# A group's decay tile times its gram: one VectorE instruction of 2048 columns in place of two of 1024

## The chip, the cores and the metric

One Trainium2 chip; the program runs on all 8 of its cores, and each core works on 128 of the 1024 tokens. The metric is the device time of the slowest core, in microseconds (us). Three executions of the kernel before were timed.

## The reference, cut to what matters

The layer is a state-space mixer (128 heads of 64 channels in 8 groups of 16 heads) whose output is multiplied by the SiLU of a feed-forward network, with a residual. The part that the change touches, in the reference's words:

```
Gm = jnp.einsum('bcihn,bcjhn->bhcij', C, B)
Y_diag = jnp.einsum('bhcij,bcjhd->bcihd', Gm * L, xs)
...
y = y * jax.nn.silu(gate)
...
x = x + s * g
```

B and C, and with them `Gm`, belong to a group; the decay `L` belongs to a head. So `Gm * L` of one group is 16 tiles of 128 x 128, each a head's decay times the same gram: 2048 columns on 128 partitions.

## The kernel before, in words

The kernel treats the own 128 tokens of a core as one chunk, and the 128 before them as a second one that enters through a low-rank form. The work runs in 18 steps over 16 units; a unit is half a group, 8 heads or 512 channels. Units 2g and 2g+1 make group g. Each engine has its own instruction list, written out by hand with semaphores, and each works through its list in order. In step s the engines project unit a = s, transpose and scale the values of unit b = s-1 and multiply them by the decays, and finish unit c = s-2.

All projection weights are float32 in HBM. SyncE's queue loads them (`w_raw`), ScalarE makes a rounded high part (`w_hi`, L402), GpSimd subtracts it to get the low part (`w_lo`, L317), and TensorE multiplies with both. GpSimd does about 13 such subtractions for a group, of 128 x 1024 each, in the order of the steps.

The feed-forward network is spread over the steps, one item in each: items 0 to 7 project (groups 0 to 3), items 8 to 15 finish it (groups 4 to 7). In every even step that carries an odd projection item, VectorE multiplies two tiles in SBUF, `ffn_up` and `ffn_silu` (L720). That happens four times.

The decay tile of a group lies in SBUF as `decay` (in the code `lm[g % 2]`), written by ScalarE (L444, L450). The function `grams` puts the masked gram into `gram_own` (`gm`, in SBUF). Then `decayed_gram(u)` (L630) multiplies the 8 tiles of unit u by it, in place.

In the odd step that belongs to group g, VectorE does `x_dt_prev` (L636), `decayed_gram(2g)`, the feed-forward item (L714, L724), `x_dt_own` (L641), a convolution block (L615, six instructions), `skip` (L647) and `add_group` (L704). In the following step it begins with `decayed_gram(2g+1)`, and goes on to unit 2g: `scale_prev` (L652), `add_own` (L660), `add_prev` (L667) and `gated` (L673). In step 16, the last before the tail, `decayed_gram(15)` stands behind `gated` instead. TensorE's `from_own(u)` (L976, 16 matmuls over 8 heads) reads the multiplied decays of unit u and `x_dt_own`; it waits for both. After it TensorE projects the next step's `bc` and first `x` block (L895), and then transposes `y` of unit 2g (`y_transposes`, L947), for which it waits for `gated`. The transposed `y` goes to ScalarE (`y_high`, L429), and behind that stands ScalarE's next `w_hi`.

Of the kernel before, what the change touches and what calls it, by code (L numbers as in the profile page):

```python
# [29 lines left out]
P = 128  # L30
NCORES = 8
NB, SEQ, HID = 4, 256, 512
OWN = SEQ * NB // NCORES
# [5 lines left out]
HPG = NH // G  # L39
# [9 lines left out]
HPU = UW // HD  # L49
# [46 lines left out]
def block_of(u, p):  # L96

    return BLOCKS * (u // 2) + 1 + 2 * (u % 2) + p


def after(engine, sem, value):

    if value > 0:
        engine.wait_ge(sem, value)


def build(nc, x_in, w_items, prev_flag, conv_w, conv_b, dt_bias, a_log, d_in, norm_w,
          gate_t, up_t, down_t, gate_s, up_s, down_s, out):
    with ExitStack() as keep:
        def sb(name, shape, dt=F32):  # L110
            return keep.enter_context(nc.sbuf_tensor(name, shape, dt))
# [4 lines left out]
        def sem(name):  # L116
            return keep.enter_context(nc.semaphore(name))
# [23 lines left out]
        lm = [sb(f"decay{n}", [P, HPG, OWN]) for n in range(2)]  # L141
# [7 lines left out]
        gp, gm = sb("gram_prev", [P, OWN]), sb("gram_own", [P, OWN])  # L149
# [41 lines left out]
        xt_mm, gram_mm, gram_done, m_done = sem("x_transposed"), sem("gram_mm"), sem("gram_done"), sem("m_done")  # L191
# [60 lines left out]
        with nc.Block() as block:  # L252
# [345 lines left out]
            def _(dve):  # L598
# [8 lines left out]
                def conv(m):  # L607

                    dve.wait_ge(tap0, 2 * (m + 1))
                    for s in range(1, TAPS):  # L610
                        for t, (src, dst, col) in enumerate(block_parts(m)):
                            if s > 1:
                                dve.wait_ge(taps, 6 * m + 2 * (s - 2) + t + 1)
                            n = dst.shape[1]
                            dve.scalar_tensor_tensor(dst[:, s:], src[:, 0:n - s], cw[:, col, TAPS - 1 - s:TAPS - s],  # L615
                                                     dst[:, s:], ALU.mult, ALU.add).then_inc(taps, 1)

                def grams(g):
                    dve.wait_ge(gram_mm, g + 1)
                    after(dve, yp_mm, 2 * g)  # L620
                    after(dve, m_done, 2 * g)
                    dve.tensor_copy(gp[:, :], pbc[:, 0:OWN])
                    dve.tensor_tensor(gm[:, :], pbc[:, OWN:2 * OWN], mask[:, :], ALU.mult).then_inc(gram_done, 1)

                def decayed_gram(u):
                    g = u // 2
                    part = lm[g % 2][:, u % 2 * HPU:(u % 2 + 1) * HPU, :]
                    dve.wait_ge(decay, g + 1)
                    dve.wait_ge(gram_done, g + 1)
                    dve.tensor_tensor(part, part, gm[:, :].unsqueeze(1).broadcast_to([P, HPU, OWN]),  # L630
                                      ALU.mult).then_inc(m_done, 1)

                def x_dt_prev(u):
                    dve.wait_ge(xt_mm, 2 * u + 1)
                    after(dve, yp_mm, u)
                    dve.tensor_tensor(by_head(xsp[:, :]), by_head(pt[:, :]), heads(dprev, u), ALU.mult).then_inc(xsp_done, 1)  # L636

                def x_dt_own(u):
                    dve.wait_ge(xt_mm, 2 * u + 2)
                    after(dve, yo_mm, u)  # L640
                    dve.tensor_tensor(by_head(xso[:, :]), by_head(pt[:, :]), heads(dt[:, 1, :], u),  # L641
                                      ALU.mult).then_inc(xso_done, 1)

                def skip(u):
                    after(dve, y_sum, u)
                    dve.wait_ge(xt_mm, 2 * u + 2)
                    dve.tensor_tensor(by_head(dx[:, :]), by_head(pt[:, :]), heads(d_row, u), ALU.mult).then_inc(dx_done, 1)  # L647

                def scale_prev(u):

                    dve.wait_ge(yp_mm, u + 1)
                    dve.tensor_tensor(by_head(pyp[:, :]), by_head(pyp[:, :]), heads(ecum, u), ALU.mult).then_inc(y_scaled, 1)  # L652

                def add_own(u):

                    dve.wait_ge(yo_mm, u + 1)
                    dve.wait_ge(dx_done, u + 1)
                    after(dve, yt_mm, u - 1)
                    after(dve, sq_done, u - 1)
                    dve.tensor_tensor(y[u % 2][:, :], pyo[:, :], dx[:, :], ALU.add).then_inc(y_sum, 1)  # L660

                def add_prev(u):

                    dst = y[u % 2][:, :]
                    dve.wait_ge(y_scaled, u + 1)
                    dve.wait_ge(y_sum, u + 1)
                    dve.tensor_tensor(dst, pyp[:, :], dst, ALU.add).then_inc(y_whole, 1)  # L667

                def gated(u):
                    dst = y[u % 2][:, :]  # L670
                    dve.wait_ge(y_whole, u + 1)
                    dve.wait_ge(gate_silu, u + 1)
                    dve.tensor_tensor(dst, pg[:, :], dst, ALU.mult).then_inc(y_done, 1)  # L673

                def y_low(u):
                    dve.wait_ge(yh_done, u + 1)
                    for t in range(UT):
                        at = u * UT + t
                        last = dve.scalar_tensor_tensor(yl[:, t, :], pt[:, t * P:(t + 1) * P], nw[:, at:at + 1],  # L679
                                                        yh[:, t, :].bitcast(F32), ALU.mult, ALU.subtract)  # L680
                    last.then_inc(yl_done, 1)
# [123 lines left out]
                for s in range(1, UNITS):  # L805
                    a, b, c = s, s - 1, s - 2
                    if s % 2 == 0:
                        decayed_gram(b)
                        scale_prev(c)
                        add_own(c)  # L810
                        add_prev(c)
                        gated(c)
                        y_low(c)
                        conv(BLOCKS * (a // 2))
                        x_dt_prev(b)
                        conv(block_of(a, 0))
                        x_dt_own(b)
                        conv(block_of(a, 1))
                        skip(b)
                        ffn(s - FFN_FROM)  # L820
                    else:
                        if c >= 0:
                            scale_prev(c)
                            add_own(c)
                            add_prev(c)
                            gated(c)
                        conv(block_of(a, 0))
                        grams(b // 2)
                        if c >= 0:
                            y_low(c)  # L830
                        if c >= 1:
                            y_variance(c // 2)
                        x_dt_prev(b)
                        if s == 1:
                            decayed_gram(0)
                        if s > 1:
                            decayed_gram(b)
                        ffn(s - FFN_FROM)
                        x_dt_own(b)
                        conv(block_of(a, 1))  # L840
                        skip(b)
                        if c >= 1:
                            add_group(c // 2)

                s, b, c = UNITS, UNITS - 1, UNITS - 2
# [1 line left out]
                add_own(c)  # L847
                add_prev(c)
                gated(c)
                decayed_gram(b)  # L850
                y_low(c)
                x_dt_prev(b)
                x_dt_own(b)
# [15 lines left out]
            def _(pe):  # L869
# [97 lines left out]

                def from_own(u):
                    pe.wait_ge(xso_done, u + 1)
                    pe.wait_ge(m_done, u + 1)  # L970
                    if u == 0:
                        pe.wait_ge(rows_done, 1)
                    after(pe, y_sum, u)
                    for h in range(HPU):
                        hs = slice(h * HD, (h + 1) * HD)
                        last = pe.matmul(pyo[:, hs], lm[u // 2 % 2][:, u % 2 * HPU + h, :], xso[:, hs],  # L976
                                         start=True, stop=True)
                    last.then_inc(yo_mm, 1)
# [65 lines left out]
                for s in range(1, UNITS):  # L1044
                    a, b, c = s, s - 1, s - 2
# [27 lines left out]
                s, b, c = UNITS, UNITS - 1, UNITS - 2  # L1073
# [4 lines left out]
                x_transposes(b, own)  # L1078
                from_prev(b)
                from_own(b)  # L1080
                put_out(c)

# [81 lines left out]
```

## Time and profile before

| what | value |
|---|---|
| time, median of 3 executions | 382.8 us (382.42 to 383.63) |
| span of the profiled execution, slowest core (core 7) | 380.2 us |
| spans of the other cores | 369.6 to 379.2 us |
| TensorE busy | 318.5 us (84% of the span) |
| VectorE busy | 279.8 us (74%) |
| ScalarE busy | 276.4 us (73%) |
| GpSimd busy | 266.5 us (70%) |
| the 16 instructions of L630 together | 33.8 us on VectorE |

The profiled execution's own device time is not recorded beside its span. The median of the timed ones is 2.6 us above the span, and this is taken for what lies around it. The span runs from the first to the last instruction of the core. Busy shares are means over the whole span; its stretches differ, so the rows below are taken stretch by stretch. An engine's instructions may overlap by some 0.07 us in the records, as the next one starts while the last one ends.

### The profile page before, as it was taken

To read this page: it belongs to the slowest core of one execution; us is meant where nothing else is said; L and a number is where in the kernel's file an instruction comes from. 1 tells how busy PE (TensorE), PEld (TensorE's weight loads), DVE (VectorE), ACT (ScalarE), POOL (GpSimd) and SP (SyncE) were. 2 spreads that over 40 slices of the span, in tenths; PEclk is the share of its full clock that TensorE was granted. 3 is DMA by queue.
4 is the path that set the end of the run, shared out by engine and by line. 5 is a ranking of instruction groups with operands and counts; after the bars stand their busy time and mean duration, and the time that the engine had idled before them with its cause. 6 is when DMAs were issued, how large, how long until landed. Compare 5 with 4: busy or idle time off the path is not lost.

```text
span 380.2 us, 7145 instructions; the slowest of 8 cores (369.6 to 380.2 us)
## 1 busy us (share of the span) xinstructions
PE 318.5 (84%) x1990; PEld 281.3 (74%) x1990; DVE 279.8 (74%) x517; ACT 276.4 (73%) x508; POOL 266.5 (70%) x133
## 2 busy tenths in 40 slices
PE   0557978995999599994999869999999989997674
PEld 0457957794898589994898758988798878885553
DVE  2435484798968979599777979596969696869563
ACT  0528599984988379791988659797979798977310
POOL 3007149990999629993699909995999599959800
PEclk9988899998999879997999969999999999999697
DMA  5984975998259934889249943778478836740000
GB/s 87 296 160 160 313 287 168 265 290 346 101 150 359 307 159 144 251 240 400 95 165 317 306 195 111 242 259 303 139 229 274 308 136 214 240 156 2 1 1 28
DMA packets 20918, 77.97 MB, mean 205 GB/s; under 512 B 2832, under 2 KB 4368, under 8 KB 19472
## 3 DMA queue, kind: packets, MB, share of 16 engines
q1 hardware_dynamic: 17856, 65.81, 52.3%
q0 software_dynamic: 1728, 11.01, 8.6%
q10 hardware_dynamic: 1296, 0.70, 1.5%
q8 instruction: 17, 0.28, 0.3%
q14 instruction: 21, 0.17, 0.2%
HBM read 77.18 MB, written 0.33 MB: 204 GB/s over the span
## 4 chain that ended last, share of the span: by engine, by line
PE 37%; issue 18%; ACT 15%; DMA 12%; DVE 11%; POOL 3%; SPq 2%; DVEq 1%; ACTq 0%; POOLq 0%
PE p_g L912 9%; DMA w_raw<-in_w_items 7%; PE p_o L926 7%; PE p_x L895 7%; ACT w_hi L402 5%; PE p_y_own L976 3%; POOL w_lo L317 3%; PE p_bc L895 3%; DVE x_conv L615 3%; DMA ffn_w<-in_up_t 3%; PE p_t L947 2%; PE p_t L940 2%; DMA decay<-cum_rows_dram 2%; PE p_bc L994 2%; SPq L259 2%
## 5 line engine op out<-in xcount | busy, mean ns | idle before, releaser
L317 POOL TENSOR_TENSOR w_lo<-w_raw,w_hi 128x1024 fp32r<-128x1024 f32 x101 | 253.6, 2538 | 88.1 <-ACT w_hi L402 87.8
L402 ACT ACTIVATE w_hi<-w_raw 128x1024 fp32r<-128x1024 f32 (+1 forms) x105 | 106.6, 1051 | 9.2 <-DMA w_raw<-in_w_items 9.2
L615 DVE SCALAR_TENSOR_TENSOR x_conv<-p_x,conv_cols,x_conv 128x255 f32<-128x255 f32 (+2 forms) x192 | 77.5, 472 | 11.1 <-ACT x_conv L413 10.6
L895 PE MATMUL p_x<-xn_hi,w_hi 128*128 128x256 f32 x256 | 74.8, 292 | 2.5 <-DVE x_conv L615 2.5
L895 PE MATMUL p_x<-xn_lo,w_hi 128*128 128x256 f32 x256 | 73.7, 288 | 0.0
L895 PE MATMUL p_x<-xn_hi,w_lo 128*128 128x256 f32 x256 | 73.5, 287 | 0.0
L429 ACT ACTIVATE y_hi<-p_t,norm_w_cols 128x128 fp32r<-128x128 f32 x64 | 18.3, 367 | 55.6 <-PE p_t L947 55.6
L895 PEld LDWEIGHTS p_x<-xn_hi,w_hi 128*128 128x128 f32 x256 | 50.3, 197 | 3.1 <-issue 2.8
L895 PEld LDWEIGHTS p_x<-xn_lo,w_hi 128*128 128x128 f32 x256 | 50.3, 197 | 0.3
L895 PEld LDWEIGHTS p_x<-xn_hi,w_lo 128*128 128x128 f32 x256 | 50.3, 196 | 0.0
L444 ACT ACTIVATE decay<-decay,cum 128x128 f32<-128x128 f32 x128 | 38.3, 395 | 3.8 <-DMA decay<-cum_rows_dram 3.8
L413 ACT ACTIVATE x_conv<-p_x,conv_bias,conv_cols 128x256 f32<-128x256 f32 x64 | 32.6, 565 | 7.8 <-PE p_x L895 7.7
L976 PEld LDWEIGHTS p_y_own<-x_dt_own,decay 128*128 128x128 f32 x256 | 30.6, 191 | 8.2 <-issue 7.8
L679 DVE SCALAR_TENSOR_TENSOR y_lo<-p_t,norm_w_cols,y_hi 128x128 fp32r<-128x128 f32 x64 | 18.0, 343 | 24.9 <-ACT y_hi L429 24.9
L630 DVE TENSOR_TENSOR decay<-decay,gram_own 128x1024 f32<-128x1024 f32 x16 | 33.8, 2115 | 0.4 <-ACT decay L450 0.4
L976 PE MATMUL p_y_own<-x_dt_own,decay 128*128 128x64 f32 x256 | 30.7, 273 | 1.9 <-DVE x_dt_own L641 1.7
L947 PE MATMUL p_t<-ident,y 128*128 128x128 f32 x64 | 12.2, 323 | 23.6 <-DVE y L673 23.4
L912 PE MATMUL p_g<-w_hi,xn_hi 128*128 128x512 f32 x64 | 29.6, 463 | 1.4 <-POOL w_lo L317 1.4
L720 DVE TENSOR_TENSOR ffn_hidden<-ffn_up,ffn_silu 128x448 f32<-128x448 f32 x4 | 29.6, 7409 | 0.7 <-DVE ffn_up L717 0.7
L926 PE MATMUL p_o<-w_hi,y_hi 128*128 128x512 f32 x64 | 27.0, 422 | 2.9 <-DVE y_lo L679 2.9
L947 PEld LDWEIGHTS p_t<-ident,y 128*128 128x128 f32 x64 | 8.5, 165 | 25.6 <-issue 25.5
L912 PE MATMUL p_g<-w_hi,xn_lo 128*128 128x512 f32 x64 | 27.2, 425 | 0.0
(125 smaller groups left out, 645.7 us busy)
## 6 DMA issues: line engine op xcount, KB each, us to landing
w_raw<-in_w_items SPq DMA_DIRECT2D x104, 512.0 KB, 6.0
decay<-cum_rows_dram SPq DMA_DIRECT2D x8, 1024.0 KB, 8.2
ffn_w<-in_gate_t POOLq DMA_DIRECT2D x4, 896.0 KB, 11.9
ffn_w<-in_up_t POOLq DMA_DIRECT2D x4, 896.0 KB, 8.9
ffn_w<-in_down_t POOLq DMA_DIRECT2D x3, 1024.0 KB, 9.0
ffn_scale<-in_gate_s SPq DMA_DIRECT2D x4, 224.0 KB, 11.1
ffn_scale<-in_up_s SPq DMA_DIRECT2D x4, 224.0 KB, 7.3
x_tok<-in_x SPq DMA_DIRECT2D x2, 256.0 KB, 3.9
```

Source lines behind the costliest of these rows:

```text
L317: pool.tensor_tensor(wlo[n % NSPLIT][:, cs], raw[n % NRAW][:, cs], whi[n % NSPLIT][:, cs].bitcast(F32), ALU.subtract).then_inc(lo_pool, 1)
L402: act.activation(whi[n % NSPLIT][:, cs], raw[n % NRAW][:, cs], ACT.Copy).then_inc(w_hi_done, 1)
L413: act.activation(dst, src, ACT.Identity, scale=cw[:, col, TAPS - 1:TAPS], bias=cb[:, col:col + 1]).then_inc(tap0, 1)
L444: last = act.activation(lm[g % 2][:, h, :], lm[g % 2][:, h, :], ACT.Relu, bias=cum[:, at:at + 1], scale=-1.0)
L615: dve.scalar_tensor_tensor(dst[:, s:], src[:, 0:n - s], cw[:, col, TAPS - 1 - s:TAPS - s], dst[:, s:], ALU.mult, ALU.add).then_inc(taps, 1)
L630: dve.tensor_tensor(part, part, gm[:, :].unsqueeze(1).broadcast_to([P, HPU, OWN]), ALU.mult).then_inc(m_done, 1)
L720: dve.tensor_tensor(hidden[:, j * FC:(j + 1) * FC], up[:, :], hsg[:, :], ALU.mult).then_inc(f_hid, 1)
L895: last = pe.matmul(bank[:, t * T:t * T + n], w[:, ks], a[:, k, T - n:T], start=k == 0 and m == 0, stop=k == KH - 1 and m == 2)
L912: last = pe.matmul(pg[:, :], a[:, k, own], w[:, ws], start=k == 0 and m == 0, stop=k == KH - 1 and m == 2)
L926: last = pe.matmul(po[:, :], a[:, t, :], w[:, ws], start=u % 2 == 0 and t == 0 and m == 0, stop=u % 2 == 1 and t == UT - 1 and m == 2)
L947: last = pe.transpose(pt[:, t * P:(t + 1) * P], y[u % 2][:, t * P:(t + 1) * P], ident[:, :])
L976: last = pe.matmul(pyo[:, hs], lm[u // 2 % 2][:, u % 2 * HPU + h, :], xso[:, hs], start=True, stop=True)
```

## The change

`decayed_gram` takes a group instead of a unit and multiplies all 16 tiles in one instruction. It stands where the first of the two stood, in the odd step; the second place is empty, in the loop and in step 16. The semaphore `m_done` counts groups instead of units, and TensorE's `from_own` and VectorE's `grams` wait for the matching number.

```diff
                 def grams(g):
                     dve.wait_ge(gram_mm, g + 1)
                     after(dve, yp_mm, 2 * g)
-                    after(dve, m_done, 2 * g)
+                    after(dve, m_done, g)
...
-                def decayed_gram(u):
-                    g = u // 2
-                    part = lm[g % 2][:, u % 2 * HPU:(u % 2 + 1) * HPU, :]
+                def decayed_gram(g):
+
+                    both = lm[g % 2][:, :, :]
                     dve.wait_ge(decay, g + 1)
                     dve.wait_ge(gram_done, g + 1)
-                    dve.tensor_tensor(part, part, gm[:, :].unsqueeze(1).broadcast_to([P, HPU, OWN]),
+                    dve.tensor_tensor(both, both, gm[:, :].unsqueeze(1).broadcast_to([P, HPG, OWN]),
                                       ALU.mult).then_inc(m_done, 1)
...
                     if s % 2 == 0:
-                        decayed_gram(b)
                         scale_prev(c)
...
                         x_dt_prev(b)
-                        if s == 1:
-                            decayed_gram(0)
-                        if s > 1:
-                            decayed_gram(b)
+                        decayed_gram(b // 2)
                         ffn(s - FFN_FROM)
...
                 gated(c)
-                decayed_gram(b)
                 y_low(c)
...
                 def from_own(u):
                     pe.wait_ge(xso_done, u + 1)
-                    pe.wait_ge(m_done, u + 1)
+                    pe.wait_ge(m_done, u // 2 + 1)
```

The instruction lists of TensorE, ScalarE, GpSimd and SyncE keep their order. On VectorE, in the odd step of a late group, the instruction between the two scalings of the transposed values becomes twice as wide (`decay` is the decay tile, `hidden_lo` the feed-forward item):

```order
 L688 TENSOR_SCALAR y_var_eps<-y_var 128x1
 L636 TENSOR_TENSOR x_dt_prev<-p_t,dt_prev 128x512
-L630 TENSOR_TENSOR decay<-decay,gram_own 128x1024
+L630 TENSOR_TENSOR decay<-decay,gram_own 128x2048
 L724 TENSOR_TENSOR hidden_lo<-p_bc,hidden_hi 128x512
 L641 TENSOR_TENSOR x_dt_own<-p_t,dt 128x512
```

So `x_dt_own` now stands behind all 2048 columns. Where that odd step ends and the even one begins, on the same engine, the second instruction is gone (`mixer_out` is `add_group`, `p_y_prev` is `scale_prev`):

```order
 L647 TENSOR_TENSOR d_x<-p_t,d_row 128x512
 L704 SCALAR_TENSOR_TENSOR mixer_out<-p_o,y_rstd,mixer_out 128x512
-L630 TENSOR_TENSOR decay<-decay,gram_own 128x1024
 L652 TENSOR_TENSOR p_y_prev<-p_y_prev,exp_cum 128x512
 L660 TENSOR_TENSOR y<-p_y_own,d_x 128x512
```

The work on `y` follows `add_group` directly. In step 16, still on VectorE, the instruction that goes stood behind `gated` (L673), whose result TensorE transposes:

```order
 L667 TENSOR_TENSOR y<-p_y_prev,y 128x512
 L673 TENSOR_TENSOR y<-p_g,y 128x512
-L630 TENSOR_TENSOR decay<-decay,gram_own 128x1024
 L679 SCALAR_TENSOR_TENSOR y_lo<-p_t,norm_w_cols,y_hi 128x128 x4
 L636 TENSOR_TENSOR x_dt_prev<-p_t,dt_prev 128x512
```

There nothing ahead of `gated` is removed.

## Rows read from the trace of the kernel before

**Rows 1.** VectorE's groups by shape: busy us, mean ns | idle before.

```profile
L630 DVE TENSOR_TENSOR decay<-decay,gram_own 128x1024 f32<-128x1024 f32 x16 | 33.8, 2115 | 0.4 <-ACT decay L450 0.4
L720 DVE TENSOR_TENSOR ffn_hidden<-ffn_up,ffn_silu 128x448 f32<-128x448 f32 x4 | 29.6, 7409 | 0.7 <-DVE ffn_up L717 0.7
...
L604 DVE TENSOR_TENSOR w_lo<-w_raw,w_hi 128x1024 fp32r<-128x1024 f32 x3 | 3.7, 1225 | 3.5 <-ACT w_hi L402 3.5
...
L604 DVE TENSOR_TENSOR w_lo<-w_raw,w_hi 128x512 fp32r<-128x512 f32 x1 | 0.7, 692 | 4.0 <-ACT w_hi L402 4.0
```

**Rows 2.** Stretches: length, then busy of PE, PEld, DVE, ACT, POOL; PEclk, DMA, GB/s.

```profile
96.40:140.50 44.10, 38.91 (x249) 35.03 (x249) 36.85 (x63) 33.77 (x64) 34.43 (x17) 0.92 0.70 232
...
266.20:304.50 38.30, 36.73 (x244) 32.36 (x244) 30.08 (x62) 33.75 (x63) 33.78 (x16) 1.00 0.70 237
...
42.00:89.00 47.00, 38.84 (x264) 34.14 (x262) 33.35 (x58) 40.77 (x76) 32.87 (x15) 1.00 0.85 274
...
350.00:354.00 4.00, 0.79 (x4) 0.31 (x2) 3.72 (x7) 1.49 (x2) 4.00 (x3) 0.81 0.01 2
```

**Rows 3.** GpSimd's timeline, group 2: start, us, instruction, count [idle before].

```profile
139.76 5.75 POOL L317 TENSOR_TENSOR w_lo<-w_raw,w_hi 128x1024 fp32r<-128x1024 f32 x2 [9.63 <-ACT w_hi L402]
...
146.02 8.10 POOL L317 TENSOR_TENSOR w_lo<-w_raw,w_hi 128x1024 fp32r<-128x1024 f32 x3
...
159.99 14.14 POOL L317 TENSOR_TENSOR w_lo<-w_raw,w_hi 128x1024 fp32r<-128x1024 f32 x6
183.77 2.41 POOL L317 TENSOR_TENSOR w_lo<-w_raw,w_hi 128x1024 fp32r<-128x1024 f32 x1 [9.63 <-ACT w_hi L402]
```

**Rows 4.** Waits of TensorE: us in total, times, longest us.

```profile
PE p_t L947 <- DVE y L673: 23.4, 6, 5.2
...
PE p_bc L994 <- DVE gram_own L623: 1.8, 1, 1.8
...
PE p_g L912 <- POOL w_lo L317: 1.4, 2, 0.7
```

**Rows 5.** VectorE's timeline in group 2.

```profile
140.52 2.73 DVE L630 TENSOR_TENSOR decay<-decay,gram_own 128x1024 f32<-128x1024 f32 x1
...
143.71 0.68 DVE L641 TENSOR_TENSOR x_dt_own<-p_t,dt 128x512 f32<-128x512 f32 x1
...
147.90 1.59 DVE L630 TENSOR_TENSOR decay<-decay,gram_own 128x1024 f32<-128x1024 f32 x1
...
167.05 7.58 DVE L720 TENSOR_TENSOR ffn_hidden<-ffn_up,ffn_silu 128x448 f32<-128x448 f32 x1 [0.17 <-DVE ffn_up L717]
```

**Rows 6.** VectorE's timeline in groups 4, 5 and 7.

```profile
231.72 0.68 DVE L641 TENSOR_TENSOR x_dt_own<-p_t,dt 128x512 f32<-128x512 f32 x1
...
266.23 3.35 DVE L630 TENSOR_TENSOR decay<-decay,gram_own 128x1024 f32<-128x1024 f32 x1
...
270.11 0.67 DVE L641 TENSOR_TENSOR x_dt_own<-p_t,dt 128x512 f32<-128x512 f32 x1
...
274.31 1.49 DVE L630 TENSOR_TENSOR decay<-decay,gram_own 128x1024 f32<-128x1024 f32 x1
...
346.81 0.68 DVE L641 TENSOR_TENSOR x_dt_own<-p_t,dt 128x512 f32<-128x512 f32 x1
...
353.24 0.69 DVE L673 TENSOR_TENSOR y<-p_g,y 128x512 f32<-128x512 f32 x1 [0.17 <-DVE y L667]
```

**Rows 7.** TensorE's timeline where it meets VectorE, groups 4 to 7.

```profile
233.19 1.89 PE L976 MATMUL p_y_own<-x_dt_own,decay 128*128 128x64 f32 x16
...
271.14 1.97 PE L976 MATMUL p_y_own<-x_dt_own,decay 128*128 128x64 f32 x16 [0.43 <-DVE x_dt_own L641]
...
317.57 0.63 PE L947 MATMUL p_t<-ident,y 128*128 128x128 f32 x4 [0.49 <-DVE y L673]
...
347.84 1.97 PE L976 MATMUL p_y_own<-x_dt_own,decay 128*128 128x64 f32 x16 [0.17 <-issue]
...
354.19 1.08 PE L947 MATMUL p_t<-ident,y 128*128 128x128 f32 x4 [3.40 <-DVE y L673]
```

## The prediction, made before the changed kernel ran

> **What bounds the kernel now.** I read the stretches of the eight groups first, then who ends the waits of TensorE, then single timelines; the page's chain of waits alone misleads here, since it books 18% of the span as "issue". Two regimes appear [rows 2]. A group with a feed-forward projection (0 to 3) takes 44.1 us, a later one (5, 6) 38.3. In a late group TensorE is busy for 36.7 of 38.3 us: it is the bound, and what it waits counts. In an early one it is busy for 38.9 of 44.1, at a granted clock of 0.92, and idles about 5 us in one place: of the 23.4 us it waited for `y` in six places, four are in groups 0 to 3 [rows 4].
>
> What makes `y` late there is L720: 448 columns for which VectorE takes 7.4 us [rows 1]. Its data are quick (512 columns of two SBUF inputs take 0.69 us undisturbed [rows 1]); it ends at 174.63, just after a run of six GpSimd subtractions that started at 159.99 and ended at 174.13 [rows 3, 5]. GpSimd then stands for 9.63 us, until `y`, its transposes, ScalarE's `y_high` and the next `w_hi` are through, and starts again at 183.77 [rows 3]. From 139.76 on it had no such gap. So an early group lasts as long as GpSimd's run plus 9.63 us. TensorE has 5 us to spare there.
>
> L630 meets GpSimd too. Alone, 1024 columns cost 1.23 us [rows 1]; in group 2 its two instructions took 2.73 and 1.59 us [rows 5]. Six undisturbed subtractions take 14.14 us, 2.36 each; the two around the first L630 take 5.75, the three around the second 8.10, so each L630 holds GpSimd up for 1.03 us as well [rows 3].
>
> **The change, part by part.**
>
> *The wide instruction.* No row shows 2048 columns. From 512 to 1024 columns two-input instructions go from 692 to 1225 ns, 1.04 ns a column, with 0.16 us fixed [rows 1]. So 1024 more columns cost 1.07 us; a full second instruction, 1.23 us, bounds it from above, and I know of nothing in the rows that makes it less than 1.0. I take 1.07. The wait for GpSimd ahead of it stays, since what releases it is unchanged.
>
> *The instruction that goes.* VectorE saves 1.49 to 1.59 us behind `add_group` [rows 5, 6], so it comes to `y` about 0.42 us earlier than now (1.49 less 1.07). That is worth something only where TensorE waits for `y` in an even step. The six waits are the four of the early groups, which stand in odd steps behind L720, one of 0.49 us at 317.57 (group 6), and one of 3.40 at 354.19 (step 16) [rows 4, 7].
>
> *What comes later.* Behind the wide instruction stand the feed-forward item, `x_dt_own`, a convolution block, `skip` and `add_group`; all start 1.07 us later. TensorE's `from_own` waits for `x_dt_own`. Where it now follows at once, it starts 0.36 us behind that instruction's end (270.78 to 271.14) [rows 6, 7]. The convolution block feeds a ScalarE instruction and a projection of the next step, neither of which TensorE waits for there [rows 4]. The feed-forward item frees a bank that TensorE needs only after `from_own`. No DMA is moved; SyncE's loads that wait for a low part behind the wide instruction are issued 1.07 us later, twice in a group, seven items ahead of their use.
>
> *Groups 0 to 3.* GpSimd is held once for 1.03 + 1.07 = 2.10 us in place of twice 1.03, so its run ends 0.05 us later: 0.2 us over four groups. The delay of `from_own` is hidden by the 5 us that TensorE has to spare; without that cover it would cost up to 1.07 each, as below. In group 0 TensorE waits 1.4 us for GpSimd's low parts shortly after [rows 4], which covers it too.
>
> *Group 4.* `x_dt_own` ends at 232.40, 1.07 later at 233.47, and `from_own` follows 0.36 behind, at 233.83 in place of 233.19 [rows 6, 7]: 0.64 us.
>
> *Group 5.* `from_own` already waits 0.43 us for `x_dt_own` [rows 7]: the whole 1.07. Nothing gives it back: TensorE did not wait for `y` in the next step, and ScalarE there waits for TensorE.
>
> *Group 6.* The same 1.07, less the 0.49 us for which TensorE waits for `y` at 317.57 and no longer would, since it arrives later and `y` sooner: 0.58.
>
> *Group 7.* `from_own` follows `x_dt_own` by 0.35 us (347.49 to 347.84); in step 16 TensorE waits 3.40 us for `gated`, which ends at 353.93 at the end of an unbroken VectorE list [rows 6, 7]. The instruction that goes stood behind `gated`, so nothing is saved ahead of it: 1.07, into the tail.
>
> Sum: 0.2 + 0.64 + 1.07 + 0.58 + 1.07 = 3.56 us on the profiled span of 380.2, 383.8. With the 2.6 us between that span and the median of 382.8, **386.4 us**. A difference of 0.3% (1.15 us) is about what a measurement of this kernel can tell from none.
>
> **Weighed against a rule.** By the rows a merged pair saves VectorE 0.16 us of fixed time, but the engine's time is not what ends the groups [rows 1, 2]. The Trainium skill, page "VectorE: DVE Perf Modes", section "Rules for kernel authors", advises to minimize the count of operations. By that rule alone the eight merges would pay, an estimated 1.3 us if the page's fixed cost of about 150 cycles (section "Side-by-side") is saved eight times: 381.5 us. The trace agrees on the fixed cost (0.16 us from the two widths) and not on where it counts.
>
> **The rivals.**
>
> *VectorE's list decides (faster).* If the end of an even step's `y` work, not `x_dt_own`, set the pace, each group would gain the 0.42 us, 8 x 0.42 = 3.4 us: 379.4. It decides where TensorE waits for `y` in even steps by more than the 1.07 us that `from_own` loses. For it speaks the wait at 317.57; against it, that it is the only one and 0.49 us long [rows 4, 7].
>
> *ScalarE takes the delay up.* ScalarE is busy for 33.8 of 38.3 us in late groups [rows 2], and the chain of waits runs partly through it. If its list were the true bound of groups 4 to 6, their 2.3 us would vanish and 0.2 + 1.07 remain: 384.1. Against it: each time, TensorE feeds ScalarE with no wait of its own between `from_own` and the next group.
>
> *The clock falls.* TensorE's granted clock fell to half in the idle 3.40 us before 354.19 (mean 0.81 over 350 to 354) [rows 2, 7]. In late groups the wait at `from_own` grows to 1.5 us. If the clock fell there, each of groups 4 to 6 would pay what early groups pay, 38.9 less 36.7, 2.2 us: 393. Against it: a wait of 1.8 us for `gram_own` lay in a stretch at 1.00 [rows 2, 4].
>
> *The wide instruction is passed over.* L720 was kept out while three GpSimd instructions ended under it [rows 3, 5]. If the wide L630 fared so, each of seven groups would lose some 7 us: 430 or more. Against it: both L630 of group 2 got in at the next GpSimd end (2.73 and 1.59 us are each less than one subtraction and their own time) [rows 5]. The Trainium skill, page "SBUF — State Buffer", section "Who interferes with whom", says that a VectorE instruction with two SBUF inputs and a GpSimd instruction that reads SBUF exclude each other, and that the one that issues first holds the ports for the whole instruction. By that rule, the trace agrees for L630, and L720's row goes further than it.
>
> **How the numbers follow.** The sum: 0.70, with a range of its own of 385.2 to 388.0 (low: groups 4 and 6 at half, 0.2 us off elsewhere; high: 1.23 us in place of 1.07, 0.6 us in early groups, and 1 us more at the low clock behind the longer wait of step 16). ScalarE: 0.12, about the edge of 0.3%, so half of it "same". VectorE: 0.08. Clock: 0.07. Passed over: 0.03. Faster by over 0.3% is 0.08; within 0.3% 0.08, the 0.06 from ScalarE and 0.02 from the sum's low end; slower 0.84. The range of 383.5 to 389.0 holds the sum, the ScalarE case and a clock that falls in one group alone, and leaves out 0.18.
>
> **What would show it.** L630 eight times, at 2.3 us in group 0, where GpSimd is still, and at 3.4 to 4.4 elsewhere; GpSimd's instruction behind it at 4.5 us in place of 3.4, and none of the later ones stretched; GpSimd's gaps of 9.6 us unchanged; the wait of `from_own` for `x_dt_own` at about 1.5 us in groups 5 to 7 in place of 0.4; group 5's stretch 1.1 us longer; step 16's wait for `y` near 4.5 us. I would be wrong if late groups kept their length, if the granted clock left 1.00 in them, or if L630 took over 5 us.

## The result, and the profile after

The changed kernel takes **388.8 us** (median of four executions, 388.03 to 390.21) against 382.8: a ratio of 1.0167, 95% interval 1.013 to 1.0205. It is slower, as forecast; the forecast of 386.4 us, +3.6, was too small by 2.4 us in these executions. Two further sets of six executions stand among the experiments: medians of 386.7 and 388.0. In a few executions one die ran at a lower clock; the medians hold these, the ratios and the means of the spans leave them out.

The profiled execution is the longest of the four, and its slowest core is core 6, not core 7. The cores of this execution: span and mean granted clock.

```profile
core 0: 379.7 us, clock 0.946
...
core 4: 372.9 us, clock 0.934
...
core 6: 388.7 us, clock 0.945
core 7: 378.1 us, clock 0.954
```

The spans lie 16 us apart (372.9 to 388.7), mostly because the cores start their first group at different times: group 0's variance instruction (`y_var_eps`) starts between 86.1 and 98.9 us after the core's first instruction, in the kernel before between 84.9 and 95.1. So one core's span says little; I compare the lengths of groups, and the mean of the eight spans. That mean is 380.6 us over the four executions, and between 376.0 and 376.8 in the sets of the kernel before: about +4.

VectorE's groups by shape in the changed kernel: busy us, mean ns | idle before.

```profile
L630 DVE TENSOR_TENSOR decay<-decay,gram_own 128x2048 f32<-128x2048 f32 x8 | 30.0, 3752 | 0.4 <-ACT decay L450 0.4
L720 DVE TENSOR_TENSOR ffn_hidden<-ffn_up,ffn_silu 128x448 f32<-128x448 f32 x4 | 27.8, 6948 | 1.1 <-DVE ffn_up L717 1.1
```

VectorE itself did gain: 30.0 us in eight instructions for 33.8 in sixteen [rows 1]. L720 is as before. The waits of TensorE (us in total, times, longest; the change moved TensorE's lines up by five, so L976 is now L971, L947 L942 and L994 L989):

```profile
PE p_t L942 <- DVE y L673: 22.3, 5, 5.2
...
PE p_y_own L971 <- DVE x_dt_own L641: 7.2, 8, 1.5
...
PE p_bc L989 <- DVE gram_own L623: 1.3, 1, 1.3
```

The wait for `y` has nearly kept its size [rows 4]; the one for `x_dt_own` has grown. In the kernel before it was:

```profile
PE p_y_own L976 <- DVE x_dt_own L641: 1.7, 4, 0.5
```

Where it comes from is seen in VectorE's timeline of group 5 on core 6:

```profile
270.22 4.42 DVE L630 TENSOR_TENSOR decay<-decay,gram_own 128x2048 f32<-128x2048 f32 x1
274.57 0.68 DVE L724 TENSOR_TENSOR hidden_lo<-p_bc,hidden_hi 128x512 fp32r<-128x512 f32 x1
275.17 0.68 DVE L641 TENSOR_TENSOR x_dt_own<-p_t,dt 128x512 f32<-128x512 f32 x1
```

L630 took 3.35 us for half the columns [rows 6], so it takes 1.07 us more, and `x_dt_own` follows as before. GpSimd on the same core, groups 2 and 5 (start, us, count [idle before]):

```profile
143.42 6.80 POOL L317 TENSOR_TENSOR w_lo<-w_raw,w_hi 128x1024 fp32r<-128x1024 f32 x2 [9.49 <-ACT w_hi L402]
...
163.69 14.15 POOL L317 TENSOR_TENSOR w_lo<-w_raw,w_hi 128x1024 fp32r<-128x1024 f32 x6
187.01 6.79 POOL L317 TENSOR_TENSOR w_lo<-w_raw,w_hi 128x1024 fp32r<-128x1024 f32 x2 [9.18 <-ACT w_hi L402]
...
270.11 6.77 POOL L317 TENSOR_TENSOR w_lo<-w_raw,w_hi 128x1024 fp32r<-128x1024 f32 x2 [5.14 <-ACT w_hi L402]
```

The pair around L630 takes 6.80 in place of 5.75, the six behind L720 14.15 as before, and the gap is still there, 9.49 and 9.18 for 9.63 [rows 3]. TensorE's timeline on core 6, groups 5, 6 and 7 and step 16:

```profile
276.20 2.33 PE L971 MATMUL p_y_own<-x_dt_own,decay 128*128 128x64 f32 x16 [1.50 <-DVE x_dt_own L641]
278.29 0.56 PE L890 MATMUL p_bc<-xn_hi,w_hi 128*128 128x256 f32 x1
278.65 0.41 PE L890 MATMUL p_bc<-xn_lo,w_hi 128*128 128x256 f32 x1
278.86 0.41 PE L890 MATMUL p_bc<-xn_hi,w_lo 128*128 128x256 f32 x1
...
316.84 2.03 PE L971 MATMUL p_y_own<-x_dt_own,decay 128*128 128x64 f32 x16 [1.50 <-DVE x_dt_own L641]
318.63 0.56 PE L890 MATMUL p_bc<-xn_hi,w_hi 128*128 128x256 f32 x1
...
357.17 1.97 PE L971 MATMUL p_y_own<-x_dt_own,decay 128*128 128x64 f32 x16 [1.24 <-DVE x_dt_own L641]
...
363.51 1.09 PE L942 MATMUL p_t<-ident,y 128*128 128x128 f32 x4 [3.39 <-DVE y L673]
```

Two things are to be seen. The wait for `x_dt_own` is 1.50 us, 0.43 plus 1.07, as forecast. Behind it a projection matmul of 256 columns follows the last one after 0.21 us (278.65 to 278.86), where it is 0.12 us in the same place of the kernel before (273.12 to 273.24): the clock has dropped. Stretches of core 6: length, busy of PE, PEld, DVE, ACT, POOL, then the granted clock, the DMA share and GB/s.

```profile
231.00:270.20 39.20, 37.53 (x253) 33.11 (x251) 29.12 (x61) 33.99 (x63) 33.61 (x16) 1.00 0.66 226
270.20:310.90 40.70, 38.11 (x244) 33.90 (x244) 29.79 (x62) 33.78 (x63) 33.94 (x16) 0.96 0.65 221
277.70:281.20 3.50, 3.50 (x19) 3.50 (x18) 3.40 (x7) 3.50 (x13) 3.50 (x2) 0.52 0.49 152
```

And the same stretches of core 7, which waits the same 1.50 us at 267.80:

```profile
261.80:300.90 39.10, 36.52 (x244) 32.34 (x244) 29.76 (x62) 33.82 (x63) 33.92 (x16) 1.00 0.67 228
...
267.00:270.50 3.50, 2.70 (x24) 2.73 (x25) 3.50 (x9) 3.50 (x8) 3.50 (x3) 1.00 0.67 233
```

A late group that took 38.30 us [rows 2] takes 39.10 where the granted clock stays at full (2.4 GHz), and 40.70 where it falls to half (1.2 GHz) for some 3.4 us behind that wait. In this execution it fell so on cores 1, 2, 4 and 6 in groups 5 and 6, on 3 and 5 in group 6 alone, on 0 and 7 in neither. In the kernel before it fell on no core in these groups.

### The profile page after: what moved, and what is told of

Read it like the earlier page. It is cut to its first block, busy times and chain, and to the rows that moved or that the text cites. A ratio compares the mean times of both kernels' runs of the same rounds, so it can differ in the third digit from the quotient of the medians.

```text
span 388.7 us, 7121 instructions; the slowest of 8 cores (372.9 to 388.7 us)
## 1 busy us (share of the span) xinstructions
PE 319.8 (82%) x1990; PEld 282.4 (73%) x1990; DVE 274.5 (71%) x509; ACT 276.4 (71%) x508; POOL 266.9 (69%) x133
## 4 chain that ended last, share of the span: by engine, by line
PE 42%; issue 20%; ACT 13%; DVE 11%; DMA 8%; SPq 3%; POOL 1%; DVEq 1%; ACTq 0%; POOLq 0%
PE p_x L890 10%; PE p_g L907 10%; PE p_o L921 7%; DMA w_raw<-in_w_items 5%; PE p_bc L890 5%; ACT w_hi L402 4%; PE p_y_own L971 4%; DVE x_conv L615 3%; PE p_t L935 2%; PE p_t L942 2%; DMA decay<-cum_rows_dram 2%; SPq L259 2%; ACT decay L450 1%; ACT L421 1%; ACT x_conv L413 1%
## 5 line engine op out<-in xcount | busy, mean ns | idle before, releaser
L971 PEld LDWEIGHTS p_y_own<-x_dt_own,decay 128*128 128x128 f32 x256 | 30.6, 193 | 14.8 <-issue 14.5
L444 ACT ACTIVATE decay<-decay,cum 128x128 f32<-128x128 f32 x128 | 38.3, 393 | 3.4 <-DMA decay<-cum_rows_dram 3.4
L971 PE MATMUL p_y_own<-x_dt_own,decay 128*128 128x64 f32 x256 | 31.4, 276 | 7.3 <-DVE x_dt_own L641 7.2
L630 DVE TENSOR_TENSOR decay<-decay,gram_own 128x2048 f32<-128x2048 f32 x8 | 30.0, 3752 | 0.4 <-ACT decay L450 0.4
L942 PE MATMUL p_t<-ident,y 128*128 128x128 f32 x64 | 11.5, 309 | 22.4 <-DVE y L673 22.3
L720 DVE TENSOR_TENSOR ffn_hidden<-ffn_up,ffn_silu 128x448 f32<-128x448 f32 x4 | 27.8, 6948 | 1.1 <-DVE ffn_up L717 1.1
L907 PE MATMUL p_g<-w_lo,xn_hi 128*128 128x512 f32 x64 | 26.7, 417 | 0.0
```

The lines of the kernel that those rows point to most:

```text
L444: last = act.activation(lm[g % 2][:, h, :], lm[g % 2][:, h, :], ACT.Relu, bias=cum[:, at:at + 1], scale=-1.0)
L630: dve.tensor_tensor(both, both, gm[:, :].unsqueeze(1).broadcast_to([P, HPG, OWN]), ALU.mult).then_inc(m_done, 1)
L720: dve.tensor_tensor(hidden[:, j * FC:(j + 1) * FC], up[:, :], hsg[:, :], ALU.mult).then_inc(f_hid, 1)
L907: last = pe.matmul(pg[:, :], a[:, k, own], w[:, ws], start=k == 0 and m == 0, stop=k == KH - 1 and m == 2)
L942: last = pe.transpose(pt[:, t * P:(t + 1) * P], y[u % 2][:, t * P:(t + 1) * P], ident[:, :])
```

## The experiments

Two theories. **A, the delay:** the kernel is slower because `x_dt_own` stands behind 1024 more columns, and TensorE has no time to spare for that in groups 4 to 7. **B, the clock:** the longer wait also lets TensorE's clock fall, and that makes the rest. (The expectations of the first four runs put both under A.) Two rivals: the surplus over the forecast is the chance of the cores' starts (S in the expectations), or GpSimd's low parts come late because the wide instruction holds GpSimd up in one piece (P). A third question is the cover: do groups 0 to 3 cost nothing because of L720?

| kernel | time, us | ratio to before (95%) | mean of the cores' spans |
|---|---|---|---|
| before (spans from four sets) | 382.5 to 382.8 | | 376.0 to 376.8 |
| after, first set | 388.8 | 1.0167 (1.0130 to 1.0205) | 380.6 |
| two halves | 403.9 | 1.0557 (1.0531 to 1.0584) | 398.2 |
| wide, behind `x_dt_own` | 381.1 | 0.9950 (0.9919 to 0.9981) | 374.2 |
| halves, behind `x_dt_own` | 380.2 | 0.9905 (0.9872 to 0.9939) | 371.4 |
| after with fillers, groups 4 to 7 | 386.6 | 1.0130 (1.0086 to 1.0175) | 379.7 |
| after, second set | 386.7 | 1.0122 (1.0093 to 1.0152) | 381.5 |
| fillers again, beside it | 386.2 | 1.0105 (1.0073 to 1.0136) | 380.0 |
| after, third set | 388.0 | 1.0130 (1.0090 to 1.0171) | 381.0 |
| fillers in groups 5 and 6 alone, beside it | 386.1 | 1.0089 (1.0058 to 1.0120) | 378.7 |
| quarters (one execution) | 398.9 | | 392.2 |
| before, product in PSUM | 360.4 | 0.9410 (0.9369 to 0.9452) | 354.7 |
| after, product in PSUM | 373.2 | 0.9733 (0.9683 to 0.9783) | 365.4 |
| wide behind `x_dt_own`, product in PSUM | 365.9 | 0.9527 (0.9471 to 0.9583) | 358.4 |
| halves behind `x_dt_own`, product in PSUM | 362.8 | 0.9471 (0.9418 to 0.9524) | 356.0 |

### The place against the width

**Two halves** do in the odd step what the wide instruction does, in two instructions: the change's move without its merge (`decayed_gram` and the counts are those of the kernel before).

```diff
-                        decayed_gram(b // 2)
+                        decayed_gram(b)
+                        decayed_gram(b + 1)
```

> Both halves stand in the odd step, ahead of the feed-forward item and x_dt_own, as two instructions of 1024 columns; nothing is merged. Theory A (what costs time is that x_dt_own, and with it from_own, stands behind the second half, and that the longer wait of TensorE then lets the granted clock fall): not faster than the merged form; about 389.5 us if the second half follows the first at once (1.23 us of delay in place of 1.07), and 396 to 402 us if GpSimd's next subtraction gets in between the halves, since x_dt_own is then 3.5 us late in each of four late groups. Rival P (the merged instruction holds GpSimd out for 2.15 us in one piece, and its low parts come late): no piece is longer than before, so about 383 us. Rival S (the six us are a matter of when the cores start, not of the change): anything from 383 to 389 without a pattern in the late groups.

Measured 403.9 us. VectorE's timeline, core 6, group 5:

```profile
273.82 6.66 DVE L630 TENSOR_TENSOR decay<-decay,gram_own 128x1024 f32<-128x1024 f32 x2
280.40 0.68 DVE L724 TENSOR_TENSOR hidden_lo<-p_bc,hidden_hi 128x512 fp32r<-128x512 f32 x1
281.00 0.68 DVE L641 TENSOR_TENSOR x_dt_own<-p_t,dt 128x512 f32<-128x512 f32 x1
```

The two take 6.66 us where the one takes 4.42: GpSimd's two subtractions from 273.70 to 279.36 lie in it, the second of them between the halves. TensorE then waits 3.74 us for `x_dt_own`, late groups take about 44.5 us with one fall of the clock in each, and the early groups stay at 44.2 although L720 takes only 1.5 to 1.7 us in all of them. Given the place, one wide instruction is worth 15 us over two. The merge is not at fault; the place is.

**Wide behind `x_dt_own`** keeps the merge and takes the delay away.

```diff
+                        x_dt_own(b)
                         decayed_gram(b // 2)
                         ffn(s - FFN_FROM)
-                        x_dt_own(b)
```

> The merged instruction of 2048 columns, moved behind x_dt_own and ahead of the feed-forward item. Theory A: x_dt_own runs while GpSimd still holds the ports, the wide instruction gets in at the same end of a subtraction as the first half did before, and ends about 2.15 us later, which is when x_dt_own ended before (270.65 against 270.78 in group 5): TensorE's wait at from_own is about 0.3 us in groups 5 and 6, the granted clock stays at 1.00 there, and the second half is gone from the even step: 381 to 383 us. Rival P: the hold of 2.15 us is the same, so about 388.8 us. Rival S: no different from the changed kernel.

Measured 0.995 of the time before. TensorE's timeline, core 1, group 5:

```profile
263.73 1.97 PE L971 MATMUL p_y_own<-x_dt_own,decay 128*128 128x64 f32 x16 [0.19 <-DVE decay L630]
```

The wait is 0.2 us in groups 5 to 7 on every core, groups 5 and 6 take 38.3 us, and the clock falls in neither. GpSimd's pair around L630 takes 6.76 us there, as in the changed kernel, so rival P falls. Group 4 pays: `from_own` waits 1.77 us for the wide instruction itself, the clock falls behind that, and the group, as a stretch of core 1, takes 42.40 us, where it took 38.7 before in the mean of the cores:

```profile
220.60:263.00 42.40, 39.59 (x252) 34.87 (x250) 31.24 (x61) 34.45 (x64) 34.59 (x16) 0.96 0.59 210
```

Against that loss stands a gain that the edit did not aim at: group 2 takes about 40 us in place of 44.0 on every core, as L720 took 1.5 us in it. So the ratio is a sum of both, and theory A is read from groups 5 and 6.

**Halves behind `x_dt_own`**: the kernel before with only `x_dt_own` moved.

```diff
-                        if s == 1:
-                            decayed_gram(0)
-                        if s > 1:
-                            decayed_gram(b)
+                        x_dt_own(b)
+                        decayed_gram(b)
                         ffn(s - FFN_FROM)
-                        x_dt_own(b)
```

> The kernel before, with x_dt_own moved ahead of the first half of 1024 columns; the second half stays where it was. Theory A: TensorE's waits of 0.43 us at from_own in groups 5 and 6 go, and 0.17 in group 7, so 381.5 to 382.5 us. Rival P: no hold changes, 382.8 us; the two are hardly apart here, and the run serves as the base for the second one.

0.9905 of the time before, lower than expected: the waits of `from_own` in groups 5 to 7 are gone as expected, and beside that several early groups fell from 44 to 40.5 us, those in which L720 took 1.5 to 1.7 us. The expectation had left L720 as it was. So theory A holds in the late groups. In the better place the merge itself shows 0.4 us in group 6 (38.3 merged, 38.7 not) and nothing in the time: 0.995 merged, 0.9905 not, with a mean of the spans of 374.2 and 371.4, in which L720's short cases differ too.

**Quarters** ask why L630 gets in and L720 does not: every 1024 columns as two of 512, in the places of before.

```diff
+                    half = HPU // 2
-                    dve.tensor_tensor(part, part, ...)
+                    dve.tensor_tensor(part[:, 0:half, :], ...)
+                    dve.tensor_tensor(part[:, half:HPU, :], ...)
```

> The kernel before with each multiplication of 1024 decay columns as two of 512, in the same places: does a short instruction with two SBUF inputs get passed over by GpSimd, as L720 with 448 columns is, because it is short? If width decides, most of the 32 take 6 to 8 us wherever GpSimd's list runs on, and the time is 430 us or more. If something else about L720 decides (its place, its tiles), each gets in at the next end of a GpSimd instruction, as the 1024 columns do: a pair then takes one more GpSimd instruction, some 2.4 us, x_dt_own is later by 2.4 to 2.6 us in each odd step, and the time is 393 to 405 us.

398.9 us. VectorE's timeline, core 2, group 5:

```profile
269.73 2.82 DVE L631 TENSOR_TENSOR decay<-decay,gram_own 128x512 f32<-128x512 f32 x1
272.48 2.87 DVE L632 TENSOR_TENSOR decay<-decay,gram_own 128x512 f32<-128x512 f32 x1
```

Each waits for one GpSimd instruction and is then let in: width is not what keeps L720 out. In this kernel most L720 themselves (27 of 32) took 1.5 to 1.7 us.

### The clock

**Fillers:** TensorE does three matmuls that nobody reads (six records in the trace) in the wait ahead of `from_own`, in the odd steps from step 9 on, so that it does not stand idle.

```diff
+                def filler(u):
+                    after(pe, y_sum, u)
+                    for _ in range(3):
+                        pe.matmul(pyo[:, 0:2 * P], gp[:, :], xsp[:, 0:2 * P], start=True, stop=True)
...
                         from_prev(b)
+                        if s >= 9:
+                            filler(b)
                         from_own(b)
```

> The changed kernel with three matmuls of 128x256 on TensorE ahead of from_own in the odd steps of groups 4 to 7, into the bank that from_own overwrites; they change no result and are there only so that TensorE has work in the 1.5 us in which it waits for x_dt_own. Theory A: the groups stay about 0.7 us longer than before each (39.0 us for group 5), but the granted clock stays at 1.00 in them, so no core shows 40.6 us: 385 to 386.5 us. If the fall of the clock were not caused by that wait, or cost nothing: 388.8 us or a little more. Rival P: 388.8 us.

386.6 us, just above the expected 385 to 386.5; groups 5 and 6 take 39.1 us on all eight cores and no clock falls in them. But the interval overlaps that of the changed kernel. So both ran again beside each other.

> The changed kernel once more, beside the one with the fillers and on the same chip, since their intervals against the kernel before overlap. If the clock's fall behind the 1.5 us wait is what the sum lacked, this kernel takes 388 to 389.5 us again, with the granted clock at half for 3.4 us behind that wait in one or two late groups of most cores, and late groups of 40.6 us there and 39.1 elsewhere. If the surplus was the chance of a few executions, the median comes down to 385.5 to 387.

> The changed kernel with three filler matmuls in the wait of the odd steps from step 9 on, once more (they change no result). If the clock's fall is what the sum lacked: no fall behind from_own in groups 4 to 6, late groups of 39.1 us on all cores, and a time 1.5 to 3.1 us below the changed kernel of the same call (one or two falls of 1.5 us on the slowest core). If the start of the cores, which differs by some 10 us, made the surplus: within 0.8 us of the changed kernel.

386.7 and 386.2 us: a difference of 0.45 us, which by these expectations speaks for the rival, and the changed kernel itself 2.1 us below its first set. The groups say something else: 39.1 us everywhere with fillers; without, the clock fell in 11 of 16 groups 5 and 6, to 40.6 us; the means of the spans differ by 1.5. What blurred the comparison was group 4: there the wait is 0 to 1.25 us, shorter than the fillers (1.46 us), and they lengthened the group from 39.0 to as much as 40.1 us. So the last pair leaves it alone:

```diff
-                        if s >= 9:
+                        if s in (11, 13):
                             filler(b)
```

> The changed kernel with the three filler matmuls in the odd steps of groups 5 and 6 alone, where the granted clock fell (they change no result). In group 4, where most cores wait 0.1 to 1.2 us, the fillers of the kernel before this one cost up to 1.0 us themselves. If the clock's fall reaches the slowest core: groups of 39.0 to 39.1 us from 4 to 6 on all cores, a mean of the cores' spans 1.9 us below the changed kernel's of the same call, and a time 1.0 to 3.0 us below. If the slowest core is mostly one that started late, whatever its clock does: the mean falls by the same 1.9 us, the time by less than 0.8.

> The changed kernel a third time, beside the one with fillers in two groups. Its first four executions gave 388.8 us with the slowest core 7.1 us above the mean of the cores, its next six on another chip 386.7 with 3.9 us. If the distance to the mean is chance from one set of executions to the next, this set lies between 386 and 389.5 us, with the mean of the cores again at 380.5 to 381.7 us. If the first set is what this kernel does and the second was lucky: 388.3 or more, with the slowest core 6.5 us or more above the mean.

386.1 us with fillers (twelve executions) and 388.0 without. The mean of the spans is 2.3 us lower; the time is 1.6 us lower by the ratios (0.0041 of 382.5), whose intervals still overlap. The same group 5 on core 0 of each; first TensorE's timeline with fillers (L966 are the fillers):

```profile
273.88 1.46 PE L966 MATMUL p_y_own<-x_dt_prev,gram_prev 128*128 128x256 f32 x6
275.54 1.97 PE L976 MATMUL p_y_own<-x_dt_own,decay 128*128 128x64 f32 x16 [0.20 <-issue]
277.32 0.36 PE L890 MATMUL p_bc<-xn_hi,w_hi 128*128 128x256 f32 x1
277.52 0.28 PE L890 MATMUL p_bc<-xn_lo,w_hi 128*128 128x256 f32 x1
```

The stretches of that core, with the columns as above:

```profile
268.80:307.90 39.10, 37.82 (x253) 33.48 (x251) 29.76 (x61) 33.78 (x63) 33.88 (x15) 1.00 0.67 224
...
276.40:279.90 3.50, 3.50 (x33) 3.50 (x32) 3.50 (x7) 3.50 (x11) 3.50 (x3) 1.00 0.32 83
```

The stretches of core 0 of the changed kernel's third set, without fillers:

```profile
266.90:307.50 40.60, 38.07 (x244) 33.90 (x245) 29.71 (x61) 33.72 (x63) 33.89 (x16) 0.96 0.68 220
...
274.10:277.60 3.50, 3.50 (x19) 3.50 (x18) 3.40 (x7) 3.50 (x12) 3.50 (x2) 0.51 0.57 151
```

With the fillers 33 matmuls fall into 3.5 us at full clock, without them 19 at half. A fall costs 1.5 us (40.60 less 39.10). In the three profiled executions of the changed kernel it happened in 31 of the 48 groups 5 and 6 (eight cores, three times), so 1.9 us for a core in the mean (2 x 31/48 x 1.5): the 2.3 by which the means differ, nearly. Theory B holds for about 2 us, by the lengths of the groups and the means of the spans; in the times alone it does not stand clear. With the clock held up the kernel still lies 3.7 us above the kernel before (386.1 less 382.5). The mean of the spans shows 2.1 of that (378.7 less 376.6 in the same set) as about the price of the delay; the rest lies in the slowest core, which is 5.2 us above the mean in place of 4.2, and outside the spans.

The rival keeps a part. The first set lay 0.8 us above the third with no more falls of the clock (10 groups of 16 in both profiles); its slowest core lay 7.1 us above the mean of the cores, in the other two sets 3.9 and 4.5. Most of that is the spread of the starts: in the first profile the slowest core ended 8.3 us above the mean of the cores, and its group 0's variance instruction had started 6.4 us after their mean.

### The cover of groups 0 to 3

L720 multiplies two SBUF tiles. Left in PSUM, one of its operands no longer comes from SBUF:

```diff
-                        dve.tensor_tensor(up[:, :], pbc[:, 0:FC], scale_row[1][:, :], ALU.mult)
+                        dve.tensor_tensor(pbc[:, 0:FC], pbc[:, 0:FC], scale_row[1][:, :], ALU.mult)
...
-                        dve.tensor_tensor(hidden[...], up[:, :], hsg[:, :], ALU.mult)
+                        dve.tensor_tensor(hidden[...], pbc[:, 0:FC], hsg[:, :], ALU.mult)
```

with the semaphore that frees the bank moved to the second. This was made to the kernel before and to the changed one, and to the two with `x_dt_own` first.

> The kernel before, with the scaled second projection of the feed-forward network left in its PSUM bank, so that L720 has one input in SBUF and one in PSUM; the numbers are the same. Theory A with the reading that an early group lasts as long as GpSimd's run plus 9.6 us because L720 waits for the end of that run: L720 takes about 0.7 us in place of 7.4, TensorE's 5 us waits for y go, and groups 0 to 3 fall from 44 us to 38.5 to 41: 362 to 371 us. If L720's wait were hidden by something else: 382 us.

> The changed kernel with the same edit of L720. Theory A: with the 5 us of cover gone, groups 1 to 3 also pay for the late x_dt_own, up to 1.07 us each and 1.6 more where the clock falls behind the wait; so the merged form costs more against this kernel's partner without the merge than the 6 us it cost with the cover: 7 to 11 us. If early groups hid the delay for another reason: again 6 us, or less.

The kernel before falls to 360.4 us, the best of all here. VectorE's groups by shape in it:

```profile
L630 DVE TENSOR_TENSOR decay<-decay,gram_own 128x1024 f32<-128x1024 f32 x16 | 39.5, 2471 | 0.4 <-ACT decay L450 0.4
...
L719 DVE TENSOR_TENSOR ffn_hidden<-p_bc,ffn_silu 128x448 f32<-128x448 f32 x4 | 2.5, 625 | 0.7 <-DVE p_bc L716 0.7
```

An early group on its core 3, as a stretch:

```profile
87.70:125.80 38.10, 37.59 (x250) 33.47 (x249) 30.73 (x62) 33.59 (x63) 34.34 (x16) 1.00 0.86 261
```

7409 ns have become 625 and 44.1 us 38.10, with TensorE busy for 37.59 of them. The Trainium skill, page "SBUF — State Buffer", section "Who interferes with whom", says that a VectorE instruction with at most one SBUF input, outside the modes that use two ports, does not contend with GpSimd. The trace agrees: 625 ns beside a GpSimd that is busy for 34.34 of 38.10 us.

The changed kernel with the same edit takes 373.2. TensorE's wait for `x_dt_own` in it (us in total, times, longest):

```profile
PE p_y_own L970 <- DVE x_dt_own L641: 13.3, 9, 3.6
```

Stretches of its core 3, an early group and a late one:

```profile
88.40:127.20 38.80, 37.40 (x249) 33.41 (x248) 30.23 (x61) 33.61 (x63) 34.40 (x16) 1.00 0.90 288
...
204.80:245.40 40.60, 38.06 (x246) 33.88 (x245) 29.81 (x60) 33.68 (x63) 33.88 (x15) 0.96 0.68 231
```

Early groups now pay too, 38.80 for 38.10 and 40.4 where the clock falls. The merge costs 12.8 us without the cover and 4 to 6 with it. In the mean of the eight cores, one profile each, groups 1 to 3 make 2.7 us of the difference: so much, falls of the clock included, had the wait behind L720 covered. Groups 4 to 6 make another 6.8, more than with the cover, as the wait is 1.5 us in group 4 too and the clock falls in 17 of the 24 groups, three times for so long that a group takes 43.7. The expectation of 7 to 11 counted falls in the early groups, but not these.

> The merged instruction behind x_dt_own, with the edit of L720. Theory A: the place and not the merge decides, so 1 us below to 4 us above the partner that has the halves and the edit of L720; early groups may lose a little where the wide instruction just misses the end of a subtraction.

> The two halves in their old places with x_dt_own ahead of the first, and the edit of L720. Theory A: the lowest time of all, about 2 us below the partner with the edit of L720 alone: 360 to 369 us.

365.9 and 362.8: both better than 373.2, neither better than 360.4, so the expected order of the last two was wrong. Most of their groups take 38.1 to 38.4 us like those of the best kernel; in the second TensorE no longer waits for `x_dt_own`, but 0.55 to 0.8 us for `y` in even steps. Their surplus lies ahead of group 0's variance instruction, which starts at 91.0 and 89.7 us in the mean of the cores, in the best kernel at 87.5. In group 0 the first L630, now behind `x_dt_own`, meets GpSimd: it takes 3.1 to 4.2 us in the first of the two and 1.6 to 2.5 in the second, and `from_own` waits for it 3.2 to 4.4 and 1.7 to 2.6 us, in the best kernel 0.4 to 2.0 for `x_dt_own`. That this is the whole surplus was not tried.

## Why the prediction was right in direction and wrong in size

- *The wide instruction, +1.07:* right. 4.42 for 3.35 us; 2.29 undisturbed; GpSimd's pair 1.05 longer.
- *Groups 0 to 3, 0.2:* right where L720 kept its 6 to 8 us, and the cover is the one named. Where an early group ran shorter (group 1, 40.3 us on cores 1, 2 and 4), L720 had taken only 1.7 us; the sum knew of no such case.
- *Groups 4 to 6, 2.29 together, and group 7:* right in place, somewhat too large. The waits of 1.50 us are those forecast; in group 5 TensorE idles for 2.58 us (39.10 less 36.52) in place of 1.57 (38.30 less 36.73), so 1.0 longer, and the group is 0.8 longer. Over the eight cores, with fillers in groups 5 and 6 and measured from one `y_var_eps` to the next, group 4 is 0.4 us longer than in the kernel before (0.64 forecast), group 5 0.8 (1.07), group 6 0.4 (0.58), and what follows 1.1 (1.07). That the whole kernel with the clock held up takes 386.1 us, +3.7, where the sum was +3.56, is therefore partly the luck of its slowest core.
- *Step 16, the wait for `y` near 4.5:* wrong, 3.39. `gated` comes later by 1.07, but so does TensorE, held by `from_own`; its wait does not grow. The 1.07 in the tail is paid once, as the sum had it.
- *The step that failed: "The clock falls", given 0.07 and priced at 2.2 us a group.* It was dismissed because one wait of 1.8 us lay in a stretch at 1.00. That row, of core 7, shows that such a wait can leave the clock up, not that it always does. Core 1 of the same trace has the other case, a wait of 2.42 us at `from_own` in group 0 and the clock at half 2 us later (a line of the timeline, then a stretch):

```profile
51.28 1.97 PE L976 MATMUL p_y_own<-x_dt_own,decay 128*128 128x64 f32 x16 [2.42 <-DVE x_dt_own L641]
...
53.40:56.80 3.40, 3.40 (x19) 3.40 (x18) 3.30 (x5) 3.40 (x8) 3.40 (x2) 0.50 0.75 265
```

In the changed kernel the clock fell behind a wait of 1.50 us in 31 cases of 48; a clock below 1.00 in late groups is what the prediction had named as a sign of being wrong. Each fall costs 1.5 us rather than 2.2, in groups 5 and 6 and not 4. In hindsight it belonged in the sum with about 2 us: 388.4, against 388.8, 386.7 and 388.0.

- *The share of the starts:* the sum was made for one core's span, and the time is that of whichever core ends last. From set to set that core lies 3.9 to 7.1 us above the mean of the cores; the forecast's range had nothing for it. The time lies 1.5 us above the slowest span, not 2.6.
- *The other rivals:* VectorE's list did not decide (its 3.8 us are gone and nothing came of them); ScalarE did not take the delay up, as groups 4 to 6 grew by 1.6 us with the clock held up; the wide instruction was never passed over.

## What to carry to other kernels

An instruction that waits for another engine, as L630 does for GpSimd's subtractions, holds up whatever stands behind it in its engine's list, so first look whether what a third engine waits for can go ahead of it; a merge that stands ahead of that can cost more than it saves. A new wait on the engine that bounds the kernel has two prices, its length and what the clock does behind it, and the second may fall on some cores only, so look at the clock of every core before calling it nothing. Before judging a short instruction by its width, read its row: one operand left in PSUM was worth 22 us here, the merge in its better place 0.4 us in one group.

## What the runs showed of the hardware

L720's time has two levels, 1.3 to 1.7 us and 6.2 to 7.7, in one and the same kernel; at the upper one it sits through three or four ends of GpSimd instructions, while L630 gets in at the first, at 512, 1024 and 2048 columns alike. The moment at which it starts counts: over all profiles with two SBUF inputs to L720, the 113 short ones started 0.8 to 1.2 us ahead of the end of the GpSimd subtraction that was running, and of the 239 long ones only 8 did. Why stays open. A wait of 1.50 us in the same place lets the granted clock fall to half on some cores and not on others of one execution; what sets that was not tried.
